# A graph network on one core: the layers between attention and hops as one block, and hop slots of 128 edges

## What was changed

`SUB` becomes 1: a step has four subtiles of 128 slots, each with its left tile and its state row. The number of steps in a hop goes from 214 to 208, the number of state rows from 428 to 832. Types and head rows are loaded for three steps at a time, the denominators are summed by ScalarE with the exponentials and carried by a scan on VectorE, the state has six buffers and comes a step later, and the registers with the rows of the windows' last states are loaded ahead of the pipeline. Norms, turns, aggregations, the mean layer, the three layers of L2 and the relation tables become one block, `graph_layers`: the nodes stay on the chip between the layers, the count tiles have four buffers that run on through all four aggregations, and the norms' windows are divided between VectorE (16) and ScalarE (9). The old functions `aggregate`, `mean_layer`, `mlp` and `relation_parts` go.

```diff
-SUB = 2
+SUB = 1
...
+def graph_layers(nc, p, d, k, xT, aggT, y, rel_hi_mid, rel_lo, qw, kw):
...
+    CB = 4
+    DW = 16
...
+            def loads(a):
+                def load(t, b, kk):
+                    if a or used(kk):
+                        sp.wait_ge(summed, (t + (a * W - CB + 1)) * G)
+                    sp.dma_start(cnt[buffer(a, b)][:, :],
+                                 (d.cnt if a else d.cntT)[bass.ds(t, 1), :, 0:N].rearrange("s p f -> p (s f)")).then_inc(in_[buffer(a, b)], 16)
+                return load
...
+            ring(sp, W, CB, loads(2))
+            ring(sp, W, CB, loads(3))
+            sp.wait_ge(norm_dve, 3)
+            sp.dma_start(d.nodes[0:DW, :, :].rearrange("w p f -> p w f"), x3[:, 0:DW, :]).then_inc(stored, 16)
+            sp.wait_ge(norm_act, 3 * AW)
+            sp.dma_start(d.nodes[DW:W, :, :].rearrange("w p f -> p w f"), x3[:, DW:W, :]).then_inc(stored, 16)
...
+            def aggregate(a, nodes):
+                for t in range(W):
+                    b, first, last = buffer(a, t % CB), t == 0, t == W - 1
+                    pe.wait_ge(in_[b], loaded(a, t % CB, t // CB))
+                    for c, at in enumerate(chunks):
+                        if first and a < 2:
+                            pe.wait_ge(cols_ready, a * G + c + 1)
+                        nc.tensor.matmul(ps[:, c, 0:at.stop - at.start], nodes[:, t * P:(t + 1) * P], cnt[b][:, at], start=first,
+                                         stop=last, skip_group_check=True).then_inc(summed, 1)
+
...
+            for l in range(3):
+                aggregate(1 + l, y if l else k.x)
+                if l == 0:
+                    pe.wait_ge(mlp_in, 16 * 8)
+                    pe.wait_ge(tail_ready, 2)
+                for c, at in enumerate(groups):
+                    pe.wait_ge(added, (1 + l) * G + c + 1)
+                    nc.tensor.matmul(ps[:, HID[c], 0:at.stop - at.start], w1[:, l, :], aggT[:, at], start=True, stop=True).then_inc(hidden_summed, 1)
+                for c, at in enumerate(groups):
+                    pe.wait_ge(hidden_ready, l * G + c + 1)
+                    nc.tensor.matmul(ps[:, OUT[c], 0:at.stop - at.start], w2[:, l, :], hT[:, at], start=True, stop=True).then_inc(out_summed, 1)
+                for g in range(G):
+                    pe.wait_ge(out_ready, l * G + g + 1)
+                    for w in range(4 * g, min(4 * g + 4, W)):
+                        mm = nc.tensor.transpose(ps[:, TURN[g], (w % 4) * P:(w % 4 + 1) * P], xT[:, w * P:(w + 1) * P], k.ident[:, :])
+                    mm.then_inc(nodes_turned, 1)
+                if l < 2:
+                    pe.wait_ge(nodes_ready, (l + 1) * G)
...
+            def norm(n):
+                act.wait_ge(centred, 2 * n + 1)
+                if n == 1:
+                    act.wait_ge(mean_squared, AW)
+                elif n:
+                    act.wait_ge(squared, n * AW)
+                for w in range(DW, W):
+                    nc.scalar.activation(spare[:, w - DW, :], k.x[:, w * P:(w + 1) * P], ACT.Square, accum_out=v[:, w:w + 1]).then_inc(squared, 1)
+                act.wait_ge(var_ready, n + 1)
+                nc.scalar.activation(v[:, :], v[:, :], ACT.Sqrt).then_inc(root_ready, 1)
+                act.wait_ge(scale_ready, n + 1)
+                for w in range(DW, W):
+                    nc.scalar.activation(k.x[:, w * P:(w + 1) * P], k.x[:, w * P:(w + 1) * P], ACT.Copy, scale=v[:, w:w + 1]).then_inc(norm_act, 1)
...
+            def norm(n):
+                c.link(nc.vector.tensor_reduce(s[:, :], x3, AX.X, ALU.add))
+                c.link(nc.vector.tensor_scalar(s[:, :], s[:, :], 1.0 / D, None, ALU.mult))
+                nc.vector.tensor_tensor(x3[:, DW:W, :], x3[:, DW:W, :], bc(s[:, DW:W, None], [P, AW, D]), ALU.subtract).then_inc(centred, 1)
+                nc.vector.tensor_tensor(x3[:, 0:DW, :], x3[:, 0:DW, :], bc(s[:, 0:DW, None], [P, DW, D]), ALU.subtract).then_inc(centred, 1)
+                dve.wait_ge(centred, 2 * n + 2)
+                c.link(nc.vector.tensor_tensor(sq3[:, 0:DW, :], x3[:, 0:DW, :], x3[:, 0:DW, :], ALU.mult))
+                c.link(nc.vector.tensor_reduce(v[:, 0:DW], sq3[:, 0:DW, :], AX.X, ALU.add))
+                dve.wait_ge(squared, (n + 1) * AW)
+                nc.vector.tensor_scalar(v[:, :], v[:, :], 1.0 / D, 1e-5, ALU.mult, ALU.add).then_inc(var_ready, 1)
+                dve.wait_ge(root_ready, n + 1)
+                nc.vector.reciprocal(v[:, :], v[:, :]).then_inc(scale_ready, 1)
+                dve.wait_ge(scale_ready, n + 1)
+                nc.vector.tensor_tensor(x3[:, 0:DW, :], x3[:, 0:DW, :], bc(v[:, 0:DW, None], [P, DW, D]), ALU.mult).then_inc(norm_dve, 1)
...
+                nc.vector.scalar_tensor_tensor(y[:, at], ps[:, other, (w % 4) * P:(w % 4 + 1) * P], rdeg[:, w:w + 1], y[:, at], ALU.mult,
+                                               ALU.add).then_inc(joined, 1)
+            dve.wait_ge(relu_ready, DW // 4)
+            c.link(nc.vector.tensor_tensor(sq3[:, 0:DW, :], y3[:, 0:DW, :], y3[:, 0:DW, :], ALU.mult))
+            nc.vector.tensor_reduce(length[:, 0:DW], sq3[:, 0:DW, :], AX.X, ALU.add).then_inc(mean_summed, 1)
+            dve.wait_ge(mean_root, 1)
+            c.link(nc.vector.tensor_scalar(length[:, :], length[:, :], 1e-6, None, ALU.add))
+            c.link(nc.vector.reciprocal(length[:, :], length[:, :]))
+            for w in range(W):
+                at = slice(w * P, (w + 1) * P)
+                c.add(nc.vector.scalar_tensor_tensor(k.x[:, at], y[:, at], length[:, w:w + 1], k.x[:, at], ALU.mult, ALU.add))
...
 def hop_edges(nc, d, k, qw, kw, rel_hi_mid, rel_lo, table, nodes, cols, result, scale_x, again):
...
+            ends = [sp.value_load(k.sub_last[0:1, w:w + 1], min_val=0, max_val=NU - 1) for w in range(HALF_W)]
+
             def load(s):
                 b = s.slot(6)
-                since(sp, hot_ready, s, 6)
-                sp.dma_start(kinds[b][:, :],
-                             type_rows[bass.ds(s.t, 1), :].rearrange("s x -> (s x)").partition_broadcast(P)).then_inc(loads_in[b], 16)
+                if s.r % BT == 0:
+                    n = min(BT, NT - s.t) if isinstance(s.t, int) else BT
+                    since(sp, hot_ready, s, B - BT + 1)
+                    sp.dma_start(kinds[s.r // BT][:, 0:n, :].rearrange("p s x -> p (s x)"),
+                                 type_rows[bass.ds(s.t, n), :].rearrange("s x -> (s x)").partition_broadcast(P)).then_inc(batch_in[s.r // BT], 16)
+                    since(sp, logits_ready, s, B - BT + 1)
+                    sp.dma_start(head_row[s.r // BT][:, 0:n, :], head_rows[:, bass.ds(s.t, n), :]).then_inc(batch_in[s.r // BT], 16)
...
             def store(s):
                 sp.wait_ge(state_ready, (s.t + 1) * HS)
+                sp.wait_ge(den_ready, s.t + 1)
                 sp.dma_start(d.state[bass.ds(s.t * HS, HS), :, :].rearrange("u p f -> p u f"),
-                             state[s.slot(3)][:, :, :]).then_inc(state_out[s.slot(3)], 16)
+                             state[s.slot(SB)][:, :, :]).then_inc(state_out[s.slot(SB)], 16)
 
             def step(s):
                 if s.exists(NT):
                     load(s)
-                if s.lag(8).exists(NT):
-                    store(s.lag(8))
-            pipeline(sp, NT, 8, B, step)
-            at = [sp.value_load(k.sub_last[0:1, w:w + 1], min_val=0, max_val=NU - 1) for w in range(HALF_W)]
-            for b in range(3):
-                sp.wait_ge(state_out[b], 16 * ((NT + 2 - b) // 3))
+                if s.lag(9).exists(NT):
+                    store(s.lag(9))
+            pipeline(sp, NT, 9, B, step)
...
+                    mm = nc.tensor.matmul(ps_sum[s.slot(SUMS)][:, u * D:(u + 1) * D],
                                           exT[s.slot(2)][:, j * P:(j + 1) * P], rt[s.slot(6)][:, j, :],
...
+                pe.wait_ge(loads_in[s.slot(6)], (s.uses(6) + 1) * 16 * HS)
+                pe.wait_ge(batch_in[s.r // BT % 2], (s.k + s.r // B + 1) * 32)
+                nc.tensor.matmul(ps[:, :], k.head_sq[:, :], head_row[s.r // BT % 2][:, s.r % BT, :], start=True, stop=False, skip_group_check=True)
...
                     act_ex = nc.scalar.activation(ex[s.slot(2)][:, at], ps_logit[s.slot(2)][:, at], ACT.Exp,
-                                                  bias=neg_max[s.slot(2)][:, u:u + 1])
+                                                  bias=neg_max[s.slot(2)][:, u:u + 1], accum_out=weight[s.slot(3)][:, u:u + 1])
...
             def states(s):
-                b = s.slot(3)
+                b, n = s.slot(SB), s.slot(3)
+                dve.wait_ge(scale_ready, s.t + 1)
+                if s.at_least(SB):
+                    dve.wait_ge(state_out[b], s.uses(SB) * 16)
+                since(dve, den_ready, s, 1)
+                dve.wait_ge(ex_ready, s.t + 1)
+                nc.vector.tensor_tensor_scan(state[b][:, :, D], scale[n][:, :], weight[n][:, :], state[(b - 1) % SB][:, HS - 1, D:MW],
```

(46 more changed lines are left out.)

396 lines of the change are left out of this document (201 added, 195 removed).

## The computation

```python
def _layernorm(x, axis=-1, eps=1e-05):
    m = jnp.mean(x, axis=axis, keepdims=True)
    v = jnp.var(x, axis=axis, keepdims=True)
    return (x - m) / jnp.sqrt(v + eps)

# L1: mean of neighbours
        agg_sum = jax.ops.segment_sum(x[nbr], tgt, num_segments=n)
        deg = jax.ops.segment_sum(jnp.ones((edge_index.shape[1],), x.dtype), tgt, num_segments=n)
        agg = agg_sum / jnp.maximum(deg, 1.0)[:, None]
        out = jax.nn.relu(x @ Wl + bl + agg @ Wr + br)
        norm = jnp.linalg.norm(out, axis=1, keepdims=True) + 1e-06
        return out / norm

# L2: three layers
        for l in range(W1.shape[0]):
            agg = x + jax.ops.segment_sum(x[src], dst, num_segments=n)
            h = jnp.maximum(agg @ W1[l] + b1[l], 0.0)
            x = jnp.maximum(h @ W2[l] + b2[l], 0.0)

# L3: three hops over the edges
        for _ in range(N_HOPS):
            h = agg[head]
            t = agg[tail]
            left = h @ q_w
            right = jnp.tanh(rel * t @ k_w)
            att = jnp.sum(left * right, axis=1)
            seg_max = jax.ops.segment_max(att, head, num_segments=n)
            e = jnp.exp(att - seg_max[head])
            seg_sum = jax.ops.segment_sum(e, head, num_segments=n)
            w = e / seg_sum[head]
            msg = w[:, None] * rel * t
            summed = jax.ops.segment_sum(msg, head, num_segments=n)
            cnt = jax.ops.segment_sum(jnp.ones_like(att), head, num_segments=n)
            agg = summed / jnp.maximum(cnt, 1.0)[:, None]
            norm = jnp.linalg.norm(agg, axis=1, keepdims=True)
            agg = agg / jnp.maximum(norm, 1e-12)
            out = out + agg + entity_emb

    x = _layernorm(x + _L0_gnn_ref(...), axis=-1)
    x = _layernorm(x + _L1_gnn_ref(...), axis=-1)
    x = _layernorm(x + _L2_gnn_ref(...), axis=-1)
    x = _layernorm(x + _L3_gnn_ref(...), axis=-1)
```

## The kernel as it stood

| | |
|---|---|
| time, median of 3 runs | 7630.38 us (7630.29 to 7637.98) |
| profiled execution, its time | 7640.86 us |
| its span | 7639.2 us |
| busy, PE (matmul) | 5168.5 us, 68% |
| busy, DVE (VectorE) | 4178.2 us, 55% |
| busy, ACT (ScalarE) | 2866.3 us, 38% |
| busy, POOL (GpSimd) | 3343.5 us, 44% |
| moved by DMA | 883.51 MB, mean 116 GB/s |

### Its profile

One profiled execution on the slowest core, in us unless ns is written; L12 is line 12 of the kernel. 1 busy time (PEld: TensorE's weight loads), 2 busy tenths in 40 slices (PEclk: granted clock), 3 DMA queues, 4 the chain that ended last, 5 costly groups with the idle time before them and its releaser, 6 DMA issues. The chain is left out here.

```text
span 7639.2 us, 121432 instructions
## 1 busy us (share of the span) xinstructions
PE 5168.5 (68%) x27793; PEld 3295.1 (43%) x27793; DVE 4178.2 (55%) x9617; ACT 2866.3 (38%) x5568; POOL 3343.5 (44%) x3809
## 2 busy tenths in 40 slices
PE   8200006775430387866886999996999996999995
PEld 4100002223420133333443766764766664766674
DVE  9300007997559998962001655554655554655554
ACT  0000004554332486840000544443545443554443
POOL 2777771111100000000000777774777774777773
PEclk9555558998665699988998999998999998999998
DMA  0000001115933121235775666666666665666665
GB/s 17 2 2 2 2 2 61 72 75 209 410 138 115 65 70 50 69 104 188 253 254 179 138 132 133 133 132 104 136 133 132 133 132 100 137 133 132 132 132 85
DMA packets 710891, 883.51 MB, mean 116 GB/s; under 512 B 127562, under 2 KB 611648, under 8 KB 691456
## 3 DMA queue, kind: packets, MB, share of 16 engines
q1 hardware_dynamic: 575632, 588.69, 28.7%
q0 software_dynamic: 129968, 291.21, 15.4%
q10 hardware_dynamic: 5184, 2.38, 0.1%
HBM read 648.43 MB, written 340.71 MB: 129 GB/s over the span
## 5 line engine op out<-in xcount | busy, mean ns | idle before, releaser
L1736 POOL DMA_INDIRECT hop_tail_rows<-nodes,hop_tail_at x2568 | 2435.0, 948 | 3005.3 <-DVE hop_tail_at L1880 2227.0
L1921 DVE TENSOR_TENSOR hop_rt<-hop_tail_rows,hop_ps_rel 128x512 f32<-128x512 f32 x642 | 441.4, 688 | 986.8 <-DMA hop_tail_rows<-nodes,hop_tail_at 948.1
L342 POOL DMA_INDIRECT slots<-sort_rec,sort_pos_i x806 | 777.8, 965 | 377.4 <-issue 245.5
L1826 ACT COPY hop_rtT<-hop_ps_rtT 128x512 f32<-128x512 f32 x642 | 376.5, 586 | 1363.2 <-PE hop_ps_rtT L1755 1358.1
L1785 PEld LDWEIGHTS hop_ps_sum<-hop_rt,hop_exT 128*128 128x128 f32 x5136 | 678.1, 192 | 320.2 <-issue 303.7
L1798 PE MATMUL hop_ps_logit<-hop_right,hop_left 128*128 128x256 f32 x2568 | 726.0, 405 | 0.0
L1778 PE MATMUL hop_ps_right<-hop_rtT,graph_kw 128*128 128x512 f32 x1284 | 718.6, 642 | 0.7 <-ACT hop_rtT L1826 0.7
L1785 PE MATMUL hop_ps_sum<-hop_rt,hop_exT 128*128 128x129 f32 x5136 | 683.8, 276 | 6.1 <-ACT hop_exT L1831 6.1
L1266 PE MATMUL asum_ps<-asum_e_all,asum_lhs 128*99 128x416 f32 (+3 forms) x1600 | 575.0, 503 | 153.0 <-DVE asum_e_all L1229 153.0
L1838 ACT ACTIVATE hop_ex<-hop_ps_logit,hop_neg_max 128x256 f32<-128x256 f32 x1284 | 539.4, 472 | 310.3 <-DVE hop_neg_max L1910 298.8
L707 PE MATMUL count_acc<-all_zerosb 128*128 128x391 bf16 x2 | 0.8, 506 | 899.3 <-PEq L230 899.3
(11 more groups left out here) (427 smaller groups left out, 9156.4 us busy)
## 6 DMA issues: line engine op xcount, KB each, us to landing
cum<-count_cum POOLq DMA_DIRECT2D x368, 391.0 KB
agg_cnt<-cnt SPq DMA_DIRECT2D x75, 1562.5 KB, 7.4
state<-hop_state SPq DMA_DIRECT2D x642, 129.0 KB
hop_kinds<-type_rows SPq DMA_DIRECT2D x642, 128.0 KB
hop_left<-left SPq DMA_DIRECT2D x1284, 64.0 KB
hop_tail_rows<-nodes,hop_tail_at POOLq DMA_INDIRECT x2568
cntT<-split_cntT POOLq DMA_DIRECT2D x25, 1600.0 KB, 31.8
split_cum<-cum SPq DMA_DIRECT2D x25, 1564.0 KB
```

The costliest lines, as they stand in the source:

```text
L342: pool.indirect_dma_start(d.slots, bass.IndirectOffsetOnAxis(ap=pos_i[:, j:j + 1], axis=0), rec[:, j, :].bitcast(I32), None).then_inc(scat ...
L1736: pool.indirect_dma_start(tail_rows[b][:, j, :], None, table_rows, bass.IndirectOffsetOnAxis(ap=tail_at[b][:, j:j + 1], axis=0)).then_inc( ...
L1921: nc.vector.tensor_tensor(rt[s.slot(6)][:, :, 0:D], tail_rows[s.slot(6)][:, :, :], ps_rel[:, :].rearrange("p (j f) -> p j f", f=D), ALU.mu ...
```

## On the chip

Run time went down by 3.2%.

The kernel after takes 7388.35 us (median of 4 runs, 7385.58 to 7389.68) against 7631.37 us of the kernel before: a ratio of 0.9679, 95% interval 0.9663 to 0.9696. That is 243 us less. The profiled execution of before took 7640.9 us, 9.5 us more than the median, so they add up to 255 us and not to 243.

What follows compares the result with a forecast made beforehand. GpSimd's gathers were taken to set the hops' step, with aggregation matmuls staying in the layers. Sum: 7630 - 90 (steps) - 15 (hops' ends) - 130 (layers) + 8 (sort) = 7403 us; predicted 7405 us, range 7320 to 7530.

Steps and rivals of the forecast that it cites:

- A hop's step is four gathers on GpSimd: Hops: four gathers of 1.244 us make a 4.98 us step; 208 steps instead of 214 save 90 us over three hops.
- What a step gets in addition has room under the gathers: Hop step: VectorE's work rises from 2.96 to about 4 us, ScalarE's 2.5 by 1.1, TensorE's stays about 4.7, under 4.98.
- DMA share 0.87: Steady hop: twice the left tiles and state rows raise DMA bytes some 40%, the share from 0.63 to an estimated 0.87.
- 15 us for the ends of the hops: Hops' ends: register loads coming ahead save some us, one more step of lag costs some; about 15 us less for three hops.
- 130 us for the layers: Layers, from 3364.9 to 4178.5 us: less idle time, shared norms and no table's way through memory save 130 us together.
- between layers: From one layer to the next: 173.6 us becomes 151, with 131 of matmuls and 20 for products and turn; 44 saved for two.
- first and second aggregation: Before these two aggregations: norm passes shared with ScalarE and the table's way through memory gone, 20 us less each.
- mean layer: Mean layer within the layers' stretch: 15 us less.
- last layer with norm and tables: Last layer, norm and relation tables at the end of the layers: together 30 us less.
- 8 us more for the sort: Sort: its rows for 832 small slots instead of 428 cost about 8 us more.
- The way to the slower side: Hops: extra transfers crowd gathers, or VectorE, SyncE or queues set a 5.5 us step; 325 us more, 7728 us; slower 0.08.

## Review

### Why the prediction was right, and which step missed

The change made the kernel 243 us faster, 7631.4 to 7388.4 us, where I forecast 225 us and 7405 us. The gain has two causes of nearly the same size. **The layers in one block take 683.0 us instead of 814.7 us; taken over alone they made the kernel 133.6 us faster. The hops take 3333.4 us instead of 3459.6 us, and that comes from the subtiles of 128 slots, which leave fewer steps (90 us) and fewer slow empty steps at a hop's end: the new hop code with subtiles of 256 ran as fast as the old one (7514.1 against 7513.0 us).** The forecast came within 17 us although its term for the hops' ends was right neither in its reason nor in its size; that the other terms were close is what held it.

- *A hop's step is four gathers on GpSimd, and six steps fewer in each of three hops give 90 us.* Right. GpSimd issued 224 gathers in 280 us after the change and 225 before. With one gather of four left out the step fell from 5.0 to 4.69 us, so the gathers do set it.
- *What a step gets in addition has room under the gathers.* Right. VectorE works 3.8 us of a step (forecast: about 4), ScalarE 3.1 us (3.6) and TensorE 4.7 us (4.7). The room is only 0.3 us: with three gathers TensorE sets the step, at 4.69 us, and is busy for 275.4 of 280 us. And the room hangs on six state buffers: with three of them the step is 6.1 us and the kernel takes 8187.5 us, as VectorE waits for the stores of four state rows. I hadn't said that.
- *DMA share 0.87.* Too high: 0.73. I scaled the share with the bytes. The bytes did rise as forecast, from 133 to 184 GB/s. But the types come in one load for three steps now, three times as much for each partition. Beside the same layers, on one chip and in the same 280 us, SyncE's queue moves 22.3 MB with either hop code at subtiles of 256: the old code does it in 39827 packets that take 40.6% of the DMA engines' time, the new one in 33902 packets and 31.4%. The Trainium skill (DMA: Bandwidth & Descriptors, "Why small descriptors are slow (HBM only)") says that every packet carries a fixed overhead; by that rule fewer and larger ones are cheaper for the same bytes, and the trace agrees in direction.
- *15 us for the ends of the hops, from register loads that come ahead, less one step of lag.* This is the step that failed: beside the 90 us of steps the hops gained 36 us, and not for that reason. Beside the same layers the new hop code at subtiles of 256 gains only 3 us against the old one (3464.5 and 3467.4 us for the hops). The early registers do save 5 us at a hop's end: from the last state row to the first load of the windows' last states it takes 2.7 us instead of 7.9 us. But in the same place the last product comes 2.5 us later and the state rows 3.2 us later behind it, and that eats it. What I had not seen is that a hop ends in empty steps whose 512 slots all name one row. Their rows land 6.5 to 11.4 us apart instead of 5, and with subtiles of 128 there are 3.25 of them instead of 6.5. When the empty slots named different rows, the hops of the kernel with 256 slots took 79 us less and those of the kernel with 128 slots 17 us less: 62 us of difference (57 us when the 128-slot code is taken from a trace on the chip of the 256-slot one). Small subtiles cost 21 us at the hops' ends in turn, and 90 + 62 - 21 = 131 us is the whole difference between 256 and 128 slots in this code (the 126 us against the kernel before come from another pair of traces, and the same hop code differs by 6 to 8 us from trace to trace).
- *Not in the forecast: what follows the store of the nodes at a hop's end.* It costs the same in sum. From that store to the next gather it took 8.6 us at the first hop's end and 14.6 us at the second before the change, and 15.1 and 8.6 us after it; the kernel with the old hop code beside the new layers has 14.5 and 8.6 us. Where the 6 us fall goes with the layers' block, then; why was not looked for.
- *130 us for the layers.* Right in sum, 131.7 us, with one term over-sized: between layers 44 forecast and 48 measured, first and second aggregation 20 each and 18.0 and 21.4, mean layer 15 and 9.5, last layer with norm and tables 30 and 34.6. A layer takes 149.8 us where I had said 151; VectorE waits 130.2 us of it for an aggregation's sums, where I had put 131 us for the matmuls without a row for it (548 us over four aggregations is 137 each). That counts are loaded ahead is a good part: when the first tiles of the last three aggregations were asked for late, these took 29 us longer. The mean layer gained less than forecast: its groups still wait for one another between ScalarE and VectorE, with 1.9 us of idle time before each group of four, and take 16.5 us (3528.6 to 3545.1).
- *8 us more for the sort.* Over-sized: all that lies ahead of the first norm became 2.6 us longer.
- *The way to the slower side: transfers crowd the gathers, or another engine sets the step.* It did not come: the step stayed at 5.0 us. But it lay close: with three state buffers instead of six the step is 6.1 us.

### What to carry to other kernels

When one engine sets the pace of a loop, work may be added to the others up to the next limit; measure that limit by leaving out part of the pacing work (here it lay 0.3 us below the step), and look again at the depth of the buffers behind every transfer that grew. Finer padding paid twice here, in steps and in empty steps, and the empty ones were dearer than full ones (6.5 to 11.4 us against 5): padding that gathers should name different rows. Here that alone took another 79 us off at 256 slots and 17 us off at 128. Two parts of a large change, each run alone, say at once which part the gain belongs to.

### What the runs showed of the hardware

- Gathers of 128 rows of 512 bytes that all read one row keep the DMA engines busy without moving much: near a hop's end 1.00 of the time at 78 GB/s in the kernel before and 0.95 at 72 GB/s in the new code with 256 slots, against 0.51 at 123 GB/s in the latter with different rows. GpSimd issues them at the same 1.25 us, so nothing on its own row tells of it; the products that wait for the rows do. The Trainium skill (DMA: Bandwidth & Descriptors, "Latency and other measured facts") states that copies at some power-of-two row pitches run at about half their rate and names shared memory channels as an unproven cause. No run here varied a pitch; the runs here show that with the same sizes the addresses alone can stretch a step's four gathers from 5 us to 8 us and more, and its cause was not looked for either.
- An exponential that also gives its sum takes a second record on ScalarE, 204 ns behind the 366 ns of a 128x128 one; four such records are 0.8 us of a step.
- A step that was set by 1.25 us of GpSimd for each gather did not notice 38% more bytes (133 to 184 GB/s): 0.948 us in the record of a gather and 0.30 us until the next one, before and after.
